# A new planned order for the image stage, and a slot table cleared in larger pieces

### What is the reference?

```python
x = patch_embed(images)                 # 64 images, 197 tokens of 128
for l in range(2):                      # attention a = 0, 1
    x = x + attention(rmsnorm(x)) @ wo.T
    h2 = rmsnorm(x)
    x = x + (silu(h2 @ wg.T) * (h2 @ wu.T)) @ wd.T
h = rmsnorm(x)
h = layernorm(h + third_attention(h))   # a = 2: softmax(-(Q - K)^2 / sqrt(d))
g = layernorm(h) * ln_g + ln_b
vals, idx = top_k(g @ w_r.T + b_r, 2)   # 2 of 8 experts for each token
out = layernorm(h + sum(softmax(vals) * experts(g)[idx]))
```

### Which lines change?

A table of offsets, one for some kinds of step, is taken off the due times in `plan`; several durations in `plan` are replaced by others. The tile of zeros grows from 4 to 258 columns, and the clearing transfer writes four pieces of 258 words for each of 128 partitions in place of 258 pieces of 4 words. GpSimd's wait for that transfer moves from before its first step to before its first send.

```diff
+ZERO_PARTS = 4
+EARLIER = {
+    "divide1": -2600, "divide2": 850, "gate0": -4650, "glu0": 700, "k_copy0": -750, "logits": 800, "max": -2950, "mean0": -50,
+    "mean4": -4450, "q0": 200, "q1": -1900, "q2": -2050, "scaled0": -1250, "slots": 450, "turn1": -2350, "v2": -5500,
+}
+def kind_of(key):
+    if key[0] in ("duo", "max", "exp", "split", "turned", "lift"):
+        return key[0]
+    return key[1][:-1] if key[1][:3] in ("glu", "tan", "gat") else key[1]
...
     def step(key, engine, busy, due, after, takes=(), ends=()):
+        due -= EARLIER.get(kind_of(key), 0)
         steps[key] = (engine, busy, due, [x for x in after if x is not None], takes, ends)
...
-        return [(f"q{a}", PE, 690, ...   (f"k{a}", PE, 690, ...
+        return [(f"q{a}", PE, 670, ...   (f"k{a}", PE, 670, ...
...
-                step(("split", n), DVE, 180, ...
+                step(("split", n), DVE, 285, ...
-                step(("lift", n), DVE, 275, ...
+                step(("lift", n), DVE, 328, ...
-                step((i, f"values{a}"), PE, 1480, ...
+                step((i, f"values{a}"), PE, 1680, ...
-        step(("duo", n), PE, 240 + 186 * max(passes), due - DUO_EARLY, after)
+        step(("duo", n), PE, 550 if max(passes) == 1 else 735, due - DUO_EARLY, after)
...
-        zeros = sb("zeros", [128, BC], U32)
+        zeros = sb("zeros", [128, all_slots // (128 * ZERO_PARTS)], U32)
...
-            sp.dma_start(slot_token.rearrange("(p n c) o -> p n (c o)", p=128, c=BC),
-                         zeros[:, None, :].to_broadcast([128, all_slots // (128 * BC), BC])).then_inc(table_cleared, 16)
+            cleared = all_slots // (128 * ZERO_PARTS)
+            sp.dma_start(slot_token.rearrange("(p n c) o -> p n (c o)", p=128, c=cleared),
+                         zeros[:, None, :].to_broadcast([128, ZERO_PARTS, cleared])).then_inc(table_cleared, 16)
...
             pool.memset(zeros[:, :], 0).then_inc(zeros_ready, 1)
-            pool.wait_ge(table_cleared, 16)
             pool.wait_ge(consts_ready, 1)
...
                 s = i % SLOTS
                 if piece == 0:
+                    if i == 0:
+                        pool.wait_ge(table_cleared, 16)
                     pool.wait_ge(slot_step[s], (i // SLOTS + 1) * SLOT_STEPS)
```

More of the change, by code:

```diff
@@ L119, in inputs @@
         pv = (f"values{a - 1}",) if a else ()
-        return [(f"q{a}", PE, 690, [src], [f"q{a}"], ()), (f"q_copy{a}", ACT_E, 410 if a < 2 else 490, [f"q{a}"], (), ()),
-                (f"k{a}", PE, 690, [src], [f"k{a}"], ()), (f"q_low{a}", DVE, 550, [f"q_copy{a}"], (), [f"q{a}"])] + \
+        return [(f"q{a}", PE, 670, [src], [f"q{a}"], ()), (f"q_copy{a}", ACT_E, 410 if a < 2 else 490, [f"q{a}"], (), ()),
+                (f"k{a}", PE, 670, [src], [f"k{a}"], ()), (f"q_low{a}", DVE, 550, [f"q_copy{a}"], (), [f"q{a}"])] + \
                ([(f"k_copy{a}", ACT_E, 590, [f"k{a}"], (), ())] if a < 2 else
@@ L161, in plan @@
                       ("sum4", PE, 700, ["square4", "square5", "y_copy"], ["sum4"], ()), ("mean4", DVE, 250, ["sum4"], (), ["sum4"]),
-                      ("root4", POOL, 1000, ["mean4"], (), ()), ("spread4", PE, 400, ["root4"], ["spread4"], ()),
-                      ("scaled4", DVE, 550, ["spread4"], (), ["spread4"])] + inputs(2, "scaled4")))
+                      ("root4", POOL, 1000, ["mean4"], (), ()), ("spread4", PE, 350, ["root4"], ["spread4"], ()),
+                      ("scaled4", DVE, 581, ["spread4"], (), ["spread4"])] + inputs(2, "scaled4")))
         last = (i - 1, "place") if i else None
@@ L170, in plan @@
                ("token_rows", ACT_E, 520, ["root6", "rows"], (), ()), ("stream_rows", ACT_E, 520, ["token_rows"], (), ["rows"]),
[L171 to L176, removed]
+               ("biased", DVE, 266, ["root6", "logits"], (), ["logits"]), ("top", DVE, 534, ["biased"], (), ()),
+               ("spare", ACT_E, 195, ["top"], (), ()),
+               ("index", DVE, 481, ["top"], (), ()), ("onehot", DVE, 210, ["index"], (), ()),
+               ("slots", PE, 453, ["onehot"], ["slots"], ()), ("count", DVE, 208, ["slots", last], (), ["slots"]),
+               ("place", DVE, 800, ["count"], (), ()), ("number", DVE, 430, ["place"], (), ()),
+               ("weigh", DVE, 544, ["spare", "number"], (), ())]
               + [(f"send{p}", POOL, 1050, ["number"] + ([f"send{p - 1}"] if p else []), (), ()) for p in range(SENDS)])
@@ L193, in plan @@
             if p % 2:
-                step(("split", n), DVE, 180, due - TURNED_EARLY, [("max", n), ("max", n - 1)])
+                step(("split", n), DVE, 285, due - TURNED_EARLY, [("max", n), ("max", n - 1)])
                 step(("turned", n), PE, 200, due - TURNED_EARLY, [("split", n)], [("turned", n)])
-                step(("lift", n), DVE, 275, due - LIFT_EARLY, [("turned", n)], (), [("turned", n)])
+                step(("lift", n), DVE, 328, due - LIFT_EARLY, [("turned", n)], (), [("turned", n)])
         if n >= 3:
@@ L212, in plan @@
                     after_values.append((i3, f"proj{a3}"))
-                step((i, f"values{a}"), PE, 1480, due + VALUES_LATER, after_values, [(i, f"pv{a}")])
+                step((i, f"values{a}"), PE, 1680, due + VALUES_LATER, after_values, [(i, f"pv{a}")])
         passes = [1 if windows[x // 4][2] == 2 else 2 for x in (n, n - 3) if 0 <= x < N]
-        step(("duo", n), PE, 240 + 186 * max(passes), due - DUO_EARLY, after)
+        step(("duo", n), PE, 550 if max(passes) == 1 else 735, due - DUO_EARLY, after)
     behind = {key: [] for key in steps}
```

### What does the profiler show before the change?

How to read it: one execution, slowest core, us unless ns; L and a number is a source line. 1 busy time by engine, 2 the same in 40 slices (tenths; PEclk the granted TensorE clock), 3 DMA queues, 4 the chain that set the end, 5 groups by cost and what they waited for, 6 DMA issues and landing times.

```text
span 3318.0 us, 83272 instructions
## 1 busy us (share of the span) xinstructions
PE 2793.2 (84%) x30568; PEld 2353.4 (71%) x30568; DVE 2373.1 (72%) x7585; ACT 1706.5 (51%) x3422; POOL 978.3 (29%) x1075
## 2 busy tenths in 40 slices
PE   1489999999999999999999999999998499997000
PEld 0367888888888888888888888888886399996000
DVE  1258888888888888888888888888886444443555
ACT  0145655666556665566565665566664254553221
POOL 0002222222222222222222222222221255553776
PEclk6689999999999999999999999999997599999555
DMA  9800111111111111111111111111100166666333
GB/s 57 39 1 21 21 24 23 27 22 24 22 29 21 21 24 22 29 21 21 24 23 28 21 24 22 25 26 21 24 7 6 28 156 165 163 166 123 102 102 97
DMA packets 156195, 151.30 MB, mean 46 GB/s; under 512 B 67776, under 2 KB 118272, under 8 KB 155744
## 3 DMA queue, kind: packets, MB, share of 16 engines
q1 hardware_dynamic: 119728, 111.98, 20.9%
q0 software_dynamic: 21952, 28.29, 4.1%
q10 hardware_dynamic: 14192, 6.46, 0.7%
HBM read 111.38 MB, written 35.23 MB: 44 GB/s over the span
## 4 chain that ended last, share of the span: by engine, by line
PE 68%; DVE 8%; ACT 8%; issue 5%; POOL 4%; DMA 3%; another core or an unknown queue 3%; POOLq 0%; SPq 0%; DVEq 0%
PE misc L1052 9%; PE misc L1090 8%; PE scoresT L997 8%; PE misc L1217 5%; PE misc L960 5%; PE misc L924 5%; PE misc L939 4%; DVE nm L1342 4%; PE misc L1102 4%; PE misc L1064 3%; PE misc L1037 3%; POOL ptw L730 2%; ACT ptw L795 2%; PE scoresT L1188 2%
## 5 line engine op out<-in xcount | busy, mean ns | idle before, releaser
L1342 DVE TENSOR_REDUCE nm<-scores 99x4 f32<-99x788 f32 x768 | 750.4, 977 | 122.4 <-PE scores L985 113.1
L682 POOL TENSOR_TENSOR rn<-ms,minus_half 99x2 f32<-99x2 f32 (+1 forms) x384 | 308.9, 804 | 1781.5 <-DVE ms L1290 1101.4
L795 ACT ACTIVATE ptw<-scoresT 99x792 f32<-99x792 f32 x768 | 636.0, 828 | 179.8 <-PE scoresT L997 162.6
L997 PE MATMUL scoresT<-q_lo,k_lo 32*99 32x198 f32 x3072 | 343.0, 266 | 5.4 <-DVE nm L1342 3.2
L960 PE MATMUL misc<-hT,wp 128*128 128x198 f32 x1536 | 330.4, 346 | 19.3 <-DVE q_hi L1362 18.1
L985 PE MATMUL scores<-k_lo,q_lo 32*99 32x198 f32 (+1 forms) x3072 | 340.3, 267 | 0.0
L691 POOL DMA_INDIRECT slot_token<-toku,slotu x256 | 253.0, 988 | 282.6 <-DVE toku L1477 224.1
L1090 PE MATMUL misc<-hT,wp 128*115 128x198 f32 x1536 | 313.8, 342 | 1.6 <-DVE hT L1307 1.6
L1052 PE MATMUL misc<-ptw,va 99*32 99x198 f32 (+1 forms) x6144 | 308.6, 341 | 2.4 <-issue 2.3
L997 PE MATMUL scoresT<-q_hi,k_hi 32*99 32x198 f32 x2048 | 269.1, 291 | 47.1 <-ACT va L789 19.1
L960 PEld LDWEIGHTS misc<-hT,wp 128*128 128x128 f32 x1536 | 254.3, 192 | 56.3 <-issue 53.9
(11 more groups left out here) (175 smaller groups left out, 6135.8 us busy)
## 6 DMA issues: line engine op xcount, KB each, us to landing
imgs<-in_img SPq DMA_DIRECT2D x64, 594.0 KB, 6.1
wp<-in_experts SPq DMA_DIRECT2D x58, 320.0 KB, 3.3
wp<-in_experts SPq DMA_DIRECT2D x59, 258.0 KB
slot_rows<-ptw SPq DMA_DIRECT2D x58, 256.0 KB, 3.6
stream_rows<-srows SPq DMA_DIRECT2D x64, 99.0 KB
out_rows<-ptw SPq DMA_DIRECT2D x197, 32.0 KB
ptw<-stream_rows ACTq DMA_DIRECT2D x98, 64.0 KB
slot_token<-toku,slotu POOLq DMA_INDIRECT x256, 3.6
```

The source lines that it names most:

```text
L682: pool.tensor_tensor(rn[s][:, 0:width], ms[s][:, 0:width], minus_half[:, 0:width], ALU.pow).then_inc(rn_ready[s], 1)
L795: act.activation(pt[m % 2][:, 2 * p:2 * p + 2, :, :], both_heads(scoresT_all), ACT.Exp, scale=SCALE).then_inc(exp_done, 1)
L997: mm = pe.matmul(scoresT[e][0:HT, k * TP:(k + 1) * TP], key[s][r:r + HK, g, k * HT:(k + 1) * HT], q[s][r:r + HK, g, :], start=(part == 0), ...
L1342: dve.tensor_reduce(nm[m % WIDE][:, :, p // 2, j:j + 2, HD].rearrange("p k e -> p e k"), both_heads(scores_all)[:, :, :, 0:T], AX.X, ALU.m ...
```

### How long did it take before?

| what | value |
|---|---|
| median of three runs | 3312.61 us (3309.9 to 3314.76) |
| time of the profiled execution | 3320.16 us |
| span in the profile | 3318.0 us |
| busy share of TensorE, VectorE, ScalarE, GpSimd | 84%, 72%, 51%, 29% |
| mean granted TensorE clock | 0.921 of full |

### What was expected?

The prediction took GpSimd's wait for the table clear to bound the start and a nearly always busy TensorE the image stage. It summed 3312.6 - 107 (start) - 18 (order) = 3188 us, range 3155 to 3214.

### What happened to the run time?

The edit saved 4.2% of the run time.

The changed kernel takes 3175.08 us (median of four runs, 3172.16 to 3178.63) against 3313.69 us of the kernel before (four runs beside it): a ratio of 0.9583, with a 95% interval of 0.9566 to 0.96, or 138.6 us less. The profiled execution has a span of 3174.1 us and a mean granted clock of 0.938.

What follows compares the result with a forecast made beforehand.

Steps and rivals of the forecast that it cites:

- Its term for the start: First inverse root, at 128.34 us behind the slot table's clear, moves to about 20.9 us; everything behind it gains 107 us.
- its term for the order: Image stage: the better order closes many small holes in TensorE's work, about 18 us, with an even chance of much less.
- the bound that it gave for it: Image stage, 200 to 2200 us: order wins at most TensorE's 58 us idle, plus a little at ends idle 24 and 41.
- the reason first given: GpSimd's start: the wait of 127.5 us moves before the first send, which ran only at 268.4 us, freeing the first root.
- Its own passing remark: Start of the kernel: input images queued behind the clear no longer wait either; no separate size given.
- The slow clock at the start: Beginning of the image stage, 129 to 200 us: clock at 0.78 of full stays with the stage, neither gained nor lost.
- The way to the other side: Image stage: new order starves TensorE, roughly 2,400 us grow by over 4.5%, time near 3,330 us; chance of slower 0.02.

### Why the number held while two of its steps did not

The main cause of the measured 138.6 us is the size of the pieces in which the slot table is cleared. With 33,024 pieces of 16 bytes the clear landed 126.1 us after its issue, with 512 pieces of 1,032 bytes 14.8 us after, and with the pieces changed alone the kernel went from 3309.06 to 3201.99 us, 107.1 us. The new plan gives the rest: alone it took the kernel to 3276.58 us, 32.5 us less.

The prediction said 3188 us, as 107 us from the start and 18 us from the order; measured were 3175.08 us, within its range of 3155 to 3214. Its term for the start held, in part by luck; its term for the order was too small, and the bound that it gave for it was wrong.

- **The 107 us of the start: the size was right, the reason first given was not.** The prediction put the moved wait first, as what lets the first inverse root run, and the larger pieces second, as what makes the clear land in time. With the wait moved alone the time was 3309.4 against 3309.06 us. Its own passing remark, that the images queued behind the clear no longer wait, was the decisive one: with the wait moved alone, TensorE stood 97.16 us on the third image's load, which SyncE took 97.59 us to issue behind the clear. With the larger pieces the clear is done before the first mean square is ready, so the wait costs nothing at either place. The Trainium skill says on its page "DMA: Bandwidth & Descriptors", under "Queues, rings and completion order", that each DMA engine takes descriptors in ring order; the 97.16 us agree, though no run separates that from the small pieces holding the DMA engines themselves (a clear from another queue was not tried). The same page, under "Specifications", names 512 bytes as the least transfer for full rate and a read-modify-write below it; 126.1 against 14.8 us agree with the first, and no run here shows the second.
- **The slow clock at the start, taken to stay with the stage, neither gained nor lost: it did stay, but for 4.5 us.** Stretches of the kernel before and of the changed one, first from about the first root's spread (129.12 and 20.89 us) to the first maximum, then the 61 us behind that (length, busy time by engine, granted clock, DMA share, GB/s):

```profile
129.00:138.91 9.91, 8.44 (x39) 7.75 (x40) 2.14 (x6) 1.72 (x4) 0.78 (x2) 0.60 0.20 78
138.91:200.00 61.09, 52.03 (x494) 41.12 (x498) 33.93 (x80) 23.35 (x44) 4.17 (x6) 0.80 0.10 31
```

```profile
20.00:26.13 6.13, 6.13 (x46) 5.55 (x45) 2.41 (x7) 1.98 (x5) 1.44 (x2) 1.00 0.33 100
26.13:87.20 61.07, 51.80 (x497) 40.87 (x500) 33.81 (x79) 23.55 (x44) 4.18 (x6) 0.80 0.09 31
```

  Behind the first maximum the clock is 0.80 in both. Ahead of it, the first root came 108.3 us earlier (128.34 less 20.03) and the first maximum 112.8 us (138.91 less 26.13). In the gap before, TensorE did nothing and the granted clock was 0.50; right behind it a group of four patch matmuls ran 1.69 us, and 0.86 us some 8 us later. Of the 4.5 us, 1.35 us are TensorE's wait for the third image's load there; the rest is put down to the clock, 0.60 against 1.00 in the first rows.
- **The luck in the 107 us.** It was read from an execution in which the clear landed after 126.1 us; in two other kernels that issue it alike it landed after 118.9 and 120.2 us. So the reading was on the long side, and the 4.5 us left out of it lean the other way. In the profile the first maximum came 112.8 us earlier; between medians the larger pieces gave 107.1 us.
- **The order's 18 us: mis-sized, it measured 32.5 us alone, and its bound was wrong.** The step that failed is that a better order can win at most TensorE's 58 us of idle time and a little at both ends of the stage. (The two stretches with 24 and 41 us idle that it named for the ends both lie at the stage's end.) Between the 65th and the 753rd of the 768 maxima the stage became 24.5 us shorter: the idle time fell by 4.0 us (57.4 to 53.4) and the busy time by 20.5 us (2088.76 to 2068.23), at the same clock. From the first to the 65th maximum it was 2.4 us (224.81 to 222.38), from the 753rd to the last 3.5 us (87.28 to 83.76). The largest fall of busy time stands in the products of q and k: 291.8 us before, 272.3 us after, for the same 1,376 matmuls. One image's turn in TensorE's timeline, before and after, each group of q and k with the row that TensorE starts next:

```profile
1407.55 1.61 PE L960 MATMUL misc<-hT,wp 128*128 128x198 f32 x8
1408.99 1.17 PE L1102 MATMUL misc<-gl,wp 115*128 115x198 f32 x6
1415.51 0.83 PE L960 MATMUL misc<-hT,wp 128*128 128x198 f32 x4
1416.18 0.51 PE L950 MATMUL misc<-wp,rn 99*128 99x99 f32 x4
1417.63 0.83 PE L960 MATMUL misc<-hT,wp 128*128 128x198 f32 x4
1418.76 0.91 PE L960 MATMUL misc<-hT,wp 128*128 128x198 f32 x4 [0.30 <-DVE q_hi L1362]
1419.60 1.55 PE L1052 MATMUL misc<-ptw,va 99*32 99x198 f32 x32
1424.79 0.91 PE L960 MATMUL misc<-hT,wp 128*128 128x198 f32 x4
1425.69 0.57 PE L1081 MATMUL misc<-aT,wp 128*128 128x198 f32 x2
```

```profile
1401.60 1.51 PE L977 MATMUL misc<-hT,wp 128*128 128x198 f32 x8
1402.94 0.43 PE L1144 MATMUL misc<-wp,xT 128*99 128x8 f32 x4
1409.88 0.83 PE L977 MATMUL misc<-hT,wp 128*128 128x198 f32 x4
1410.55 0.60 PE L987 MATMUL misc<-wp,hT 128*99 128x128 f32 x4
1426.92 1.58 PE L977 MATMUL misc<-hT,wp 128*128 128x198 f32 x8
1428.43 1.55 PE L1069 MATMUL misc<-ptw,va 99*32 99x198 f32 x32
1436.55 0.83 PE L977 MATMUL misc<-hT,wp 128*128 128x198 f32 x4
1437.22 0.51 PE L967 MATMUL misc<-wp,rn 99*128 99x99 f32 x4
```

  In both plans an image's q and k come as two pairs (eight matmuls) and two single products (four). Before, one pair is broken by a wait of 0.30 us for a bank. It took 1.97 us from its start to the start of the products with `ptw` (1417.63 to 1419.60), where the unbroken pair in front of the same products took 1.51 us after (1426.92 to 1428.43): 0.46 us more, of which the profile calls 0.30 us idle and the other 0.16 us busy. So the wait cost more than the idle time that stands for it. Time also went where no idle time stands: before, a single product took 0.67 us to the next group's start in front of the products with `rn`, and 0.90 us in front of those with `aT`. Summed in this way q and k took 4.98 us of the image's turn before and 4.19 us after.

  These 0.79 us are more than the 0.43 us by which an image became shorter (2146.15 and 2121.62 us over 57.3 images), since other lines gave and took. The wait for VectorE's `q_hi` did not go; it now stands before the products of v, 42.0 us in 57 waits. In busy time the sums of squares rose by 8.5 us and the products with `gl` by 6.0 us (135.0 to 141.0), the patches fell by 7.2 us. By the list of waits, three short ones for each image (18.4, 17.5 and 13.7 us in all) became a single longer one. That such a change of waits and of neighbours in the list lowers the busy time is read from the rows, and how the 20.5 us divide between the two stays open: no run changed one pair alone. The Trainium skill warns on "Perfetto Trace Analysis", under "Identifying the Most-Contended Engine", that matmul busy time is a poor measure of how near TensorE is to its peak; the 20.5 us agree.
- **The way to the other side** that the prediction named was a plan that starves TensorE. It did not come with this plan, but it was near: with the new durations and no offsets the kernel took 3254.8 us, and with the offsets and the old durations 3276.35 us, against 3201.99 us with neither (all three with the larger pieces). Idle time between the 65th and the 753rd maximum rose to 88.0 and 133.0 us; without the offsets the granted clock there also fell to 0.50 at times, 0.99 on the mean, so not all of that loss is waiting. Neither half of the plan gains by itself; the offsets fit the durations that they are used with. Which of the sixteen offsets matter was not tried.

### What carries over to other kernels?

Before a wait is moved, look at what else stands in the queue behind the transfer it waits for: here the load issued after a slow clear was held as well, and only the faster clear, of what was tried, freed both. Issuing the clear later, behind the loads of more images, or from another queue was not tried; the table is first written at 268.4 us in the kernel before. Where a DMA's destination is contiguous, write it in long runs: here the same 516 KB went from 126.1 to 14.8 us by a source tile of 258 columns in place of 4. Durations and offsets of a planner are one setting: carried over by halves they cost 53 and 74 us here, where together they gained 32.5 us (3309.06 to 3276.58 with the old clear). When TensorE looks busy, compare the starts of its groups and not only its idle time: 0.16 us of the 0.46 us by which a broken pair took longer stood as busy time here.

### What was not expected of the hardware?

TensorE's busy time for the same matmuls at the same granted clock fell by 20.5 us (1.0%) from their order alone (2068.22 us with the plan changed alone), so idle time was no bound on what an order is worth here. The clear of the same table landed 118.9, 120.2 and 126.1 us after its issue in three kernels that issue it alike.
